# Attention keys in tiles of 128 from token 0, three turned groups over three banks, and an earlier weight split in a fused transformer block

### What is the reference?

```python
# B=4 images of 36 patches, one class token, 512 text tokens: T = 549 tokens, C = 256
h = concat([patch_tokens(x), txt], axis=1)                 # (4, 549, 256)
# attention: 16 heads of 64, causal
q, k, v = (einsum('ntc,hdc->nhtd', layernorm(h), w) for w in (w_q, w_k, w_v))
a = einsum('nhtd,nhsd->nhts', q, k) / sqrt(64)
a = softmax(where(causal, -inf, a), axis=3)
h = h + einsum('nhts,nhsd->nthd', a, v).reshape(n, t, -1) @ w_o
# mixture of experts: top 2 of 8, F = 512
out = h + moe(layernorm(h))                                # silu(x@gate) * (x@up) @ down, weighted
```

### What does the change do?

The keys are cut into five tiles at multiples of 128 (the last of 37), while the queries stay cut as they were. Each query tile then reaches 37 keys into a key tile of its own number, the "edge": five small products per head with a part of the identity turn those edges, and one copy with stride writes all five. The rest is turned in three groups a head (key tile 0; tiles 1 and 3; tile 2), six items that go round three PSUM banks; the separate turning of the first tile goes. The values product has fewer columns for each later key tile. The score tile 1 is made 166 wide instead of 256. K is projected right after Q, ahead of the turning, except for the first pair of an image. The order of score tiles, groups and value products changes on all engines. ScalarE's split of the expert weights moves between two copies of turned groups; GpSimd's lower part comes ahead of its products of the pair and is written over the raw weights instead of to a buffer of its own.

```diff
+KSTART = [128 * j for j in range(NT)]
+KSIZE = [min(128, T - 128 * j) for j in range(NT)]
+EDGE = T - KSTART[-1]
+KSPAN = T + EDGE
+KBACK = KSPAN - 128
+TGROUPS = [(0,), (1, 3), (2,)]
-NTURN = NT
+NTURN = 3
+        turn_banks = [turned[0], turned[1], y_first]
...
-            probT = shared[:, 0:2048].rearrange("p (a h n) -> p a h n", a=2, h=2)
-            probT0 = sb("probT0", [T0, 2, T0])
+            def probT(h, j, lo, hi):
+                at = KSPAN * j if h == 0 else T + KBACK * (NT - 1 - j)
+                return shared[0:KSIZE[j], at + lo:at + hi]
+            edges = [shared[:, 0:NT * KSPAN].rearrange("p (k n) -> p k n", k=NT)[:, :, 0:EDGE],
+                     shared[:, T:T + NT * KBACK].rearrange("p (k n) -> p k n", k=NT)[:, :, 0:EDGE]]
...
 # GpSimd
                     def split_lower(b, p):
-                        if p == 0:
-                            pool.wait_ge(zero_out, 32)
                         for k in range(2):
                             pool.wait_ge(es_hi_done, (b * NPAIR + p) * 2 + k + 1)
-                            nc.gpsimd.tensor_tensor(es_lo[:, k, :], es_raw[:, k, :], es_hi[:, k, :].bitcast(F32),
+                            nc.gpsimd.tensor_tensor(es_raw[:, k, :].bitcast(F32R), es_raw[:, k, :], es_hi[:, k, :].bitcast(F32),
                                                     ALU.subtract).then_inc(es_lo_done, 1)
...
                         for p in range(NPAIR):
+                            if not last:
+                                split_lower(b, p)
                             if p + 1 < NPAIR or not last:
                                 norm(b, p + 1)
-                            if not last:
-                                split_lower(b, p)
...
 # TensorE
-                        parts = [(0, HT), (HT, TP)] if wide else [(0, max(n, 256) if i else n)]
+                        parts = [(0, HT), (HT, TP)] if wide else [(0, n)]
...
-                    def turn_p(b, p, j):
+                    def turn_p(b, p, group):
                         at_pair = b * NPAIR + p
                         for h in range(2):
-                            pe.wait_ge(turn_done[h], 1 + at_pair * NTURN + j)
-                            for i in reversed(range(max(j, 1), NT)):
...
+                            item = 2 * group + h
+                            into = turn_banks[item % 3]
+                            if item == 0:
+                                pe.wait_ge(turn_done[0], 1 + at_pair * NTURN)
+                                pe.sem_inc(passed_pe, 1)
+                                pe.wait_ge(turn_done[1], 1 + at_pair * NTURN)
+                                pe.sem_inc(passed_pe, 1)
+                            elif item == 2:
+                                pe.wait_ge(y_done, 1 + at_pair)
+                            elif item >= 3:
+                                pe.wait_ge(turn_done[(item - 3) % 2], 1 + at_pair * NTURN + (item - 3) // 2 + 1)
+                            at = 0
+                            for j in TGROUPS[group]:
+                                for i in reversed(range(j + 1, NT)):
...
+                                    mm = nc.tensor.transpose(
+                                        into[:, at + (i - j - 1) * 128:at + (i - j) * 128],
+                                        prob[:, p % 2, h, P_AT[i] + KSTART[j]:P_AT[i] + KSTART[j] + 128],
+                                        ident[:, :])
+                                at += (NT - 1 - j) * 128
+                            if group == NTURN - 1:
+                                pe.wait_ge(norm_done, (at_pair + 1) * len(BY_POOL))
+                                pe.sem_inc(passed_pe, 1)
+                                for k in range(NT):
+                                    j = NT - 1 - k if h else k
+                                    rows = SIZE[j]
+                                    mm = nc.tensor.matmul(
+                                        into[0:EDGE, at + k * EDGE:at + (k + 1) * EDGE],
+                                        prob[0:rows, p % 2, h, P_AT[j] + KSTART[j]:P_AT[j] + KSTART[j] + EDGE],
+                                        ident[0:rows, rows - EDGE:rows], start=True, stop=True)
                             mm.then_inc(turn_ready[h], 1)
...
-                    def turn_first(b, p):
...
                     def weigh(b, p, j):
...
-                            pe.wait_ge(turn_done[h], 1 + at_pair * NTURN + j + 1)
+                            pe.wait_ge(turn_done[h], 1 + at_pair * NTURN + (NTURN if j else 1))
+                        lo = max(KSTART[j], T0)
...
-                            mm = nc.tensor.matmul(y_text[64 * h:64 * h + 64, at:512], v[0:SIZE[j], j, cols],
-                                                  probT[0:SIZE[j], j % 2, h, 0:512 - at],
+                            mm = nc.tensor.matmul(y_text[64 * h:64 * h + 64, lo - T0:512], v[0:KSIZE[j], j, cols],
+                                                  probT(h, j, lo - KSTART[j], T - KSTART[j]),
...
                             if more and nxt:
                                 project(fr, "Q", nxt)
+                                project(fr, "K", nxt)
                             turn_p(b, p, 0)
                             if more and nxt == 0:
                                 project(fr, "Q", nxt)
-                            if more:
                                 project(fr, "K", nxt)
                             turn_p(b, p, 1)
-                            turn_first(b, p)
                             weigh(b, p, 0)
-                            for j in range(NT):
-                                if more:
-                                    scores(fr, nxt, NT - 1 - j)
-                                if j + 2 < NT:
-                                    turn_p(b, p, j + 2)
-                                if j + 3 < NT:
-                                    weigh(b, p, j + 1)
-                                elif j + 2 > NT - 1:
-                                    weigh(b, p, j)
+                            if more:
+                                scores(fr, nxt, 4)
+                            turn_p(b, p, 2)
+                            if more:
+                                scores(fr, nxt, 3)
+                                scores(fr, nxt, 2)
+                            weigh(b, p, 1)
+                            weigh(b, p, 2)
+                            weigh(b, p, 3)
+                            if more:
+                                scores(fr, nxt, 1)
+                            weigh(b, p, 4)
                             weigh_first(b, p)
+                            if more:
+                                scores(fr, nxt, 0)
...
 # ScalarE
+                            if more and nxt:
+                                upper_qk(fr, "Q", nxt)
                             if p:
                                 take_y(b, p - 1)
                             if more and nxt:
-                                upper_qk(fr, "Q", nxt)
+                                upper_qk(fr, "K", nxt)
                             take_turned(b, p, 0)
...
                             take_turned(b, p, 1)
-                            take_first(b, p)
-                            for j in range(NT):
-                                if j + 2 < NT:
-                                    take_turned(b, p, j + 2)
-                                if more:
-                                    expo(fr, nxt, NT - 1 - j)
                             if not last:
                                 split_upper(b, p)
+                            if more:
+                                expo(fr, nxt, 4, (0,))
+                            take_turned(b, p, 2)
+                            if more:
+                                expo(fr, nxt, 4, (1,))
+                                for i in DOWNWARD[1:]:
+                                    expo(fr, nxt, i)
...
 # VectorE
                             if more:
+                                masked(fr, nxt, 4)
+                            take_turned(b, p, 2)
+                            if more:
+                                masked(fr, nxt, 3)
+                                shares(b, p + 1, 4)
+                                masked(fr, nxt, 2)
+                                shares(b, p + 1, 3)
+                                masked(fr, nxt, 1)
+                                masked(fr, nxt, 0)
                                 shares(b, p + 1, 2)
                                 norm_one(b, p + 1)
                                 shares(b, p + 1, 1)
```

More of the change, by code:

```diff
@@ L245, in fusion_block_kernel @@
             wo_hi, wo_lo, yhi_done, ylo_done = (sem(n) for n in ("wo_hi", "wo_lo", "yhi_done", "ylo_done"))
[L246 removed]
+            edge_zero = sem("edge_zero")
             start = Frame(FIRST, 0, 1, 0, values_apart=True)
@@ L341, in store_piece @@
                         sp.wait_ge(es_lo_done, n + 1)
-                        for half, t in enumerate((es_hi, es_lo)):
```

(85 more changed lines are left out.)

16 lines of the change are left out of this document (6 added, 10 removed).

### What did one profiled run look like?

The page is one execution under the profiler, slowest core; times in us unless marked ns, Lnnn a source line. Parts: engine busy times, 40 slices in busy tenths (PEclk is TensorE's granted clock), DMA queues, the critical chain, the costliest instruction groups (busy, mean ns, idle before and its releaser), DMA issues. The chain is left out here.

```text
span 948.6 us, 19393 instructions
## 1 busy us (share of the span) xinstructions
PE 854.0 (90%) x5952; PEld 652.3 (69%) x5952; DVE 540.0 (57%) x1562; ACT 432.6 (46%) x1188; POOL 384.0 (40%) x460
## 2 busy tenths in 40 slices
PE   4999999989999998999999999998079998999992
PEld 3766666777666686666668767747078887888882
DVE  2776666745666664666767566645643443444441
ACT  2357767505767631777671466751003322223220
POOL 1045646303646420556550233421153444455541
PEclk9999999999999997999999999989558999999997
DMA  9503232311233311232421000001782666543334
GB/s 223 158 2 121 81 134 91 101 61 39 98 125 99 113 57 61 68 123 79 134 82 59 21 2 2 1 1 45 259 288 46 178 178 178 146 88 59 55 47 115
DMA packets 57346, 90.52 MB, mean 95 GB/s; under 512 B 5974, under 2 KB 27080, under 8 KB 57192
## 3 DMA queue, kind: packets, MB, share of 16 engines
q1 hardware_dynamic: 49176, 78.16, 25.1%
q0 software_dynamic: 8064, 11.02, 6.9%
HBM read 53.11 MB, written 37.68 MB: 96 GB/s over the span
## 5 line engine op out<-in xcount | busy, mean ns | idle before, releaser
L406 POOL TENSOR_TENSOR prob<-prob,share 128x549 f32<-128x549 f32 (+4 forms) x288 | 188.1, 676 | 296.2 <-DVE share L910 292.0
L716 ACT ACTIVATE prob<-prob,low 128x549 f32<-128x549 f32 (+4 forms) x320 | 169.2, 530 | 29.0 <-DVE low L904 26.2
L904 DVE CUSTOM_DVE_ANT_0 prob<-work,mask 128x552 f32<-128x552 f32 (+4 forms) x320 | 133.1, 459 | 38.9 <-PE work L544 33.9
L564 PE MATMUL turned<-ident,prob 128*128 128x128 f32 (+1 forms) x896 | 138.1, 285 | 4.3 <-DVE shared L928 2.0
L593 PE MATMUL y_text<-shared,v_mem 37*64 37x512 f32 (+4 forms) x640 | 133.2, 494 | 0.0
L564 PEld LDWEIGHTS turned<-ident,prob 128*128 128x128 f32 (+1 forms) x896 | 99.9, 136 | 34.0 <-issue 22.8
L726 ACT ACTIVATE shared<-turned 37x512 f32<-37x512 f32 (+4 forms) x160 | 74.6, 466 | 91.1 <-PE turned L564 90.0
L1210 POOL DMA_INDIRECT ysum<-yb,row x42 | 66.5, 1583 | 109.3 <-DMA ysum<-yb,row 87.5
L544 PEld LDWEIGHTS work<-qk_hi 64*128 64x128 f32 (+1 forms) x384 | 34.1, 171 | 91.4 <-DVE low L904 43.7
L864 DVE TENSOR_TENSOR qk_lo<-work,qk_hi 128x552 fp32r<-128x552 f32 x64 | 46.9, 732 | 85.3 <-ACT qk_hi L697 85.3
L481 PE MATMUL work<-xhi,weights_a 128*128 128x276 f32 x256 | 81.7, 319 | 11.7 <-issue 6.9
(11 more groups left out here) (190 smaller groups left out, 1809.0 us busy)
## 6 DMA issues: line engine op xcount, KB each, us to landing
ring<-wsplit SPq DMA_DIRECT2D x16, 1536.0 KB, 9.3
wsplit<-es_hi SPq DMA_DIRECT2D x48, 256.0 KB, 2.1
wsplit<-es_lo SPq DMA_DIRECT2D x48, 256.0 KB, 2.4
shared<-_L_ffn_kernel_gating_EDF SPq DMA_DIRECT2D x16, 256.0 KB, 2.8
shared<-in_L_ffn_kernel_up_EDF SPq DMA_DIRECT2D x16, 256.0 KB, 2.9
shared<-in_L_ffn_kernel_down_EFD SPq DMA_DIRECT2D x16, 256.0 KB, 2.9
out<-ysum SPq DMA_DIRECT2D x1, 2196.0 KB, 8.9
acc<-in_txt SPq DMA_DIRECT2D x4, 512.0 KB, 8.8
```

The costliest lines, as they stand in the source:

```text
L406: nc.gpsimd.tensor_tensor(rows, rows, share[0:SIZE[i], p % 2, i, h:h + 1].to_broadcast([SIZE[i], SEEN[i]]), ALU.mult).then_inc(norm_done, 1)
L564: mm = nc.tensor.transpose(turned[h][0:SIZE[j], at:at + 128], prob[:, p % 2, h, P_AT[i] + START[j]:P_AT[i] + START[j] + SIZE[j]], ident[:, :])
L716: nc.scalar.activation(rows, rows, ACT.Exp, scale=-1.0, bias=low[0:SIZE[i], p % 2, i, h:h + 1], accum_out=total[0:SIZE[i], p % 2, i, h:h + ...
L904: nc.vector.tensor_tensor_reduce(dst, src, m, 1.0, 3.0e38, ALU.add, ALU.min, low[rows, p % 2, i, h:h + 1]).then_inc(unit_free, 1)
```

### How long did it take before?

| | |
|---|---|
| median of 3 executions | 947.58 us (946.05 to 950.75) |
| profiled execution, time | 950.31 us |
| profiled execution, span | 948.6 us |
| mean granted TensorE clock | 0.945 |
| busy: PE (TensorE matmul) | 854.0 us, 90% |
| busy: DVE (VectorE) | 540.0 us, 57% |
| busy: ACT (ScalarE) | 432.6 us, 46% |
| busy: POOL (GpSimd) | 384.0 us, 40% |
| transposes of the probabilities, L564 | x896, 138.1 us busy |
| products with the values, L593 | x640, 133.2 us busy |

### What was predicted before the run?

TensorE was taken to bound the attention: a net 0.5 us a pair from its queue plus 0.25 us of waits made 0.75 us, some 23 us for 31 pairs, shaded to 927 us, range 910 to 944.

### Did it help?

Faster: a run takes 3.2% less time than it did.

| | before | after |
|---|---|---|
| median | 946.99 us (946.05 to 950.75) | 917.21 us (916.33 to 918.35) |
| ratio, 95% interval | | 0.9679 (0.965 to 0.9708) |
| profiled execution, span | 948.6 us | 914.6 us |
| mean granted TensorE clock | 0.945 | 0.942 |

The change makes the kernel 29.8 us faster. Run once more later, beside the kernel before on that chip, the changed kernel took 922.16 us against 948.88 us, a ratio of 0.9714 (0.9685 to 0.9743).

A forecast was written before the change was run, and what follows sets the result against it.

The forecast's parts named there:

- the limiting engine: In the attention's slices, TensorE was taken as the bound, 90% busy or more at full clock nearly throughout.
- Eight transposes fewer: In TensorE's queue, transposes drop from 28 to 20 a pair at 0.10 us each: 0.8 us off.
- Edge products: In TensorE's queue, ten added products of 37 columns a pair at 0.12 us each: 1.2 us back.
- Products with the values: In weighing by values, columns fall from 1792 to 1428 a head: 364 fewer, 0.6 us off.
- Waits on banks and the split: At the turned items, a third bank, Q and K projected ahead and the moved weights' split save 0.25 us of waits.
- The earlier split on GpSimd moves nothing.: On GpSimd, the earlier split should finish before its next products are ready, so no time was counted.
- The narrower second score tile: In the second tile's scores, 256 to 166 columns give perhaps 0.1 us.
- The chain that was feared: From last wide scores to first transposes: little slack; it or edge products stall TensorE 1 us a pair, 957 us; slower 0.08.

### Why was the prediction right?

The prediction was 927 us, 20.6 us faster; measured were 917.2 us, 29.8 us faster (26.7 us faster when it was repeated on another occasion). The direction, the limiting engine and the prices of transposes and edge products held; the term of the products with the values was half its measured size, the narrower scores gave nothing, and the step that gave GpSimd's earlier split no effect was wrong.

An interval, below, is the time from the last product of one pair of heads to that of the next. The eight pairs of an image have seven; the first five are ordinary, the sixth leads into the pair in which VectorE also normalizes the next image's tokens.

**Main cause.** TensorE's queue sets the length of the attention, and the change takes 1.22 us net out of each ordinary pair of heads, 14.61 to 13.39 us: the products with the values give 1.16 us, the transposes with their waits 1.05 us and the two transposes of the first tile 0.19 us, and the new edge products take 1.20 us back. From the first pair to the last the attention shrinks from 569.1 to 536.6 us, 32.5 of the 34.0 us between the two profiled executions, and about 23 us of that lie in ordinary pairs. With eight transposes a pair added again and nothing else, the changed kernel took 949.2 us and not 922.2 us, so that work in this queue does reach the time: 27 us, with an ordinary pair 0.86 us longer.

**Eight transposes fewer, forecast 0.8 us.** Right: 0.86 us when eight were put back.

**Edge products, forecast 1.2 us of cost.** Right: ten products take 1.20 us of the queue, priced from two products of the same size in the kernel before. One of them, with 37 columns, costs 0.12 us where a transpose of 128 columns costs 0.10. The rows show that five products a head are ten matmul instructions, 0.06 us each, while a transpose is one; that this is the reason is argued, not shown. The Trainium skill, "TensorE: Matmul & The Clock Gate", Terms, calls the transpose mode four times faster for FP32; no run here shows such a factor. A column of a transpose costs 0.8 ns and a column of an edge product 3.2 ns, but the two are not of one length, and a further column of the long products with the values cost 0.8 ns a head (0.57 us for 364 columns of two heads).

**Products with the values, forecast 0.6 us, measured 1.16 us.** This is the step that was mis-sized. The columns I had right: with the old 1792 columns a head put back the products took 0.57 us longer. What I left out is that three of them now stand in a row. Each one apart had begun behind scores, and with the old alternation put back alone the products took 0.30 us more a pair, with an ordinary interval of 13.70 us for 13.39. (The kernel then took 924.9 us, which does not show it by itself: one with ordinary pairs of 13.39 us took 926.8 us on the same occasion.) These two explain 0.87 of the 1.16 us. Of the remaining 0.29 us, 0.17 us came with the weight split: in the pairs of the last image of the kernel before, which have no split, the same products take 4.00 us and not 4.17. The last 0.12 us stay open.

**Waits on banks and the split, forecast 0.25 us together.** In the transposes' own places it came as forecast: they gave 1.05 us, 0.8 us for eight fewer and 0.25 us of waits. The causes I had not told apart. The third bank by itself is worth 0.38 us a pair in the new order: with two banks TensorE waited for ScalarE's copy, an ordinary pair took 13.77 us, and the kernel took 934.1 us. The split's place I had counted as a gain too. It is one only in the old order: moved alone in the kernel before, it shortens an ordinary pair by 0.37 us. In the new order it gives ordinary pairs nothing: with the split put back they stayed at 13.39 us, and the kernel took 923.7 us against 922.2 us side by side. In the old order the delay to ScalarE's copies reached TensorE; in the new order, with Q and K projected ahead and a third bank, only 0.10 us of it is left. The pairs of the last image, which have no split, show how much that was: they went from 14.08 to 13.29 us, 0.79 us, while those with a split gained 1.22 us. So some 0.43 us a pair are the cure of the split's delay, part of it in the transposes' waits and part in the products with the values; the new order brings it without the new place.

**"The earlier split on GpSimd moves nothing."** Wrong, though small. In the seventh pair of an image VectorE normalizes the next image's tokens, and these instructions lengthen beside GpSimd's split, from 1.77 to 3.22 us in the changed kernel. The sixth interval takes 14.47 us with the split ahead and 13.97 us with the split behind. In return the split behind meets VectorE between two images, where one subtraction of VectorE took 2.87 us for 0.55, and the three stretches there are 3.4 us longer together. Both effects are a few microseconds in all, and the times do not resolve them. In the kernel before, the split moved alone lost 2.08 us in the sixth interval. Of the seven intervals of an image the first five gained 1.7 us together, the sixth lost 2.1 and the seventh gained 1.1, so that 0.7 us an image was left; the time shows nothing of it (949.5 us, a ratio of 1.0002).

**The narrower second score tile, forecast 0.1 us.** The tile's place in the queue went from 0.55 to 0.49 us, but all scores with their waits take 0.07 us more. The projections behind the last scores now wait 0.27 us for VectorE's last masks, while two wide groups of scores, now in a row, take 1.18 us for 1.37 apart. The term gave nothing.

**The chain that was feared** (last wide scores, exponential, GpSimd's products, first transposes) stays hidden in ordinary pairs: the first transposes follow the projections without a gap. It shows where no projection stands ahead, in the last pair of all, with 3.06 us of waiting for GpSimd.

**Why the error was moderate.** I forecast 0.75 us a pair and 1.22 came in ordinary ones, and I shaded the sum for a chain that did not bind; on the other side the sixth interval gained 0.13 us only. The three stretches between images, counted at 0.75 us each like any pair, gave 4.7 us together, and the seventh intervals 1.05 us each; neither was foreseen, and that they cover what the sixth intervals lack is luck. Undone one at a time, the parts are worth 0.86 (transposes), 0.44 (columns, as it reached the interval), 0.31 (row) and 0.38 us (bank); with 0.19 for the first tile's transposes and 1.20 for the edges, both read from the trace, that makes 0.98 us of the 1.22 us. They do not add exactly, as 0.43 us of cured delay belongs to several of them at once: how it divides between the third bank and the projections ahead was not measured.

### What carries over to other kernels?

Where one queue is full, price each group by the distance to the next start, and add the handovers as a term of their own: three products in a row were 0.30 us cheaper than the same three between other work. Two cures for one wait (here an earlier place for the split, 0.37 us a pair by itself, and a new order with a further bank) need not add; test each in the order in which it will live. And compare variants side by side: the same kernel read 917.2 and 922.2 us on two occasions, while its interval between pairs was 13.39 us both times.

### What did the runs show of the hardware?

VectorE's tensor_scalar from SBUF to SBUF slows beside a GpSimd tensor_tensor, as the kernel before with the weight split moved alone shows. The 37-row one took 0.40 us alone and 1.40 us when it began 0.03 us after GpSimd's first subtraction of two (2.71 us together), so that it ended about when that one did; the four of 128 rows took 1.37 us alone and 2.47 us beside the second. The Trainium skill, "SBUF — State Buffer", Who interferes with whom, says that VectorE in a two-port mode, which a tensor_scalar can enter, and GpSimd block each other for a whole instruction. The trace agrees with the blocking: 1.77 us became 3.87 us, with the waiting in the first two of the five instructions (1.40 and 1.50 us). That these instructions ran in such a mode is not shown.
